# Adjacency in row blocks, block scales from Gram products, three blocks' degrees from fp32 matmuls

**Profile.** One profiled execution on the slowest core, in us unless ns is written; L12 is line 12 of the kernel. 1 busy time (PEld: TensorE's weight loads), 2 busy tenths in 40 slices (PEclk: granted clock), 3 DMA queues, 4 the chain that ended last, 5 costly groups with the idle time before them and its releaser, 6 DMA issues.

```text
span 110.2 us, 3094 instructions; the slowest of 8 cores (109.0 to 110.2 us)
## 1 busy us (share of the span) xinstructions
PE 88.4 (80%) x1266; PEld 75.0 (68%) x1266; DVE 66.0 (60%) x242; ACT 41.7 (38%) x89; POOL 33.5 (30%) x47
## 2 busy tenths in 40 slices
PE   0006899996275595999999999699979999999991
PEld 0001486895230183999999994587659999999990
DVE  1094999854999827996646787431238854433221
ACT  6007899908000690243210135563735523320000
POOL 2003979999999408000000010610320000000000
PEclk9999999999655555569999999999999999999999
DMA  0999997290000000000000000000000000001111
GB/s 16 253 285 324 327 303 281 69 311 4 6 0 0 3 0 0 6 0 0 0 6 0 9 0 0 0 9 0 0 0 6 0 6 0 0 6 48 48 54 48
DMA packets 4190, 6.69 MB, mean 61 GB/s; under 512 B 464, under 2 KB 2768, under 8 KB 4176
## 3 DMA queue, kind: packets, MB, share of 16 engines
q1 hardware_dynamic: 4176, 6.49, 19.5%
HBM read 5.96 MB, written 0.52 MB: 59 GB/s over the span
## 4 chain that ended last, share of the span: by engine, by line
PE 56%; DVE 12%; ACT 12%; POOL 7%; DMA 6%; issue 2%; SPq 1%; POOLq 0%; DVEq 0%; ACTq 0%
PE psY L432 9%; PE psT L432 8%; PE psT L430 8%; PE psT L429 8%; PE psY L429 8%; PE psY L430 8%; DMA A<-in_adj_dram 6%; POOL ATh L222 5%; ACT absA L277 4%; DVE ATl L656 3%; POOL A L209 2%; ACT Zh L290 2%; ACT HV L295 2%; DVE Zl L687 1%; ACT xn L270 1%
## 5 line engine op out<-in xcount | busy, mean ns | idle before, releaser
L432 PE MATMUL psY<-Zl,ATh 128*128 128x128 f16 x148 | 28.2, 229 | 2.9 <-DVE Zl L687 2.9
L429 PE MATMUL psY<-Zh,ATh 128*128 128x128 f16 x148 | 28.3, 229 | 0.7 <-ACT Zh L290 0.7
L430 PE MATMUL psY<-Zh,ATl 128*128 128x128 f16 x148 | 28.4, 229 | 0.0
L429 PE MATMUL psT<-Zh,ATh 128*128 128x128 f16 x148 | 27.6, 226 | 0.0
L430 PE MATMUL psT<-Zh,ATl 128*128 128x128 f16 x148 | 27.5, 226 | 0.0
L432 PE MATMUL psT<-Zl,ATh 128*128 128x128 f16 x148 | 27.5, 226 | 0.0
L432 PEld LDWEIGHTS psY<-Zl,ATh 128*128 128x128 f16 x148 | 15.2, 103 | 3.9 <-DVE Zl L687 3.9
L429 PEld LDWEIGHTS psY<-Zh,ATh 128*128 128x128 f16 x148 | 15.1, 102 | 2.3 <-ACT Zh L290 1.9
L290 ACT ACTIVATE Zh<-R,zrow 128x128 f16<-128x128 f32 x24 | 9.5, 401 | 18.1 <-DVE R L894 10.4
L430 PEld LDWEIGHTS psY<-Zh,ATl 128*128 128x128 f16 x148 | 15.2, 103 | 0.2
L429 PEld LDWEIGHTS psT<-Zh,ATh 128*128 128x128 f16 x148 | 15.1, 102 | 0.0
(11 more groups left out here) (175 smaller groups left out, 178.7 us busy)
## 6 DMA issues: line engine op xcount, KB each, us to landing
A<-in_adj_dram SPq DMA_DIRECT2D x8, 512.0 KB, 10.4
x_in<-in_x_dram SPq DMA_DIRECT2D x2, 256.0 KB, 4.6
D<-in_adj_dram SPq DMA_DIRECT2D x8, 64.0 KB, 14.3
out_dram<-result SPq DMA_DIRECT2D x8, 64.0 KB, 1.6
w_in<-in_L_gnn_weight_dram SPq DMA_DIRECT2D x1, 448.0 KB, 16.0
w_in<-in_L_gnn_Ws_dram SPq DMA_DIRECT2D x1, 192.0 KB, 4.5
bias_b<-in_L_gnn_bias_dram SPq DMA_DIRECT2D x1, 64.0 KB, 15.5
```

The costliest lines, as they stand in the source:

```text
L429: nc.tensor.matmul(y_tile(p, t), h, z[:, k, :], start=first and k == ks[0], stop=False)
L430: nc.tensor.matmul(y_tile(p, t), l, z[:, k, :], start=False, stop=False)
L432: last = nc.tensor.matmul(y_tile(p, t), h, zl[:, k, :], start=False, stop=(k == M - 1 and (p != 2 or t % 2 == 1)))
```

**Old kernel.**

| | before |
|---|---|
| time, median of 3 runs | 112.04 us (111.94 to 113.0) |
| time of the profiled execution | 112.01 us |
| span of that execution, slowest core | 110.2 us (cores 109.0 to 110.2) |
| mean granted TensorE clock, by core | 0.905 to 0.907 of full |
| busy: PE, DVE, ACT, POOL | 88.4, 66.0, 41.7, 33.5 us |
| chain that ended last | PE 56%, DVE 12%, ACT 12%, POOL 7%, DMA 6% |

**Reference program.**

```
deg  = (adj without its diagonal).sum(axis=1);  dinv = deg > 0 ? 1/sqrt(deg) : 0
L    = -dinv[:, None] * (adj without its diagonal) * dinv[None, :]
h    = relu(layernorm(x))
T1   = L h;  T2 = 2 L T1 - h
x    = x + h Ws[0] + T1 Ws[1] + T2 Ws[2] + bias
h    = relu(layernorm(x))
out  = x + h V[0] + sum over k=1..3 of adj^k h (V[k] + V[3+k])
```

**Modification.** The adjacency comes untransposed in blocks of 128 target rows (each held with the source node on the partitions), with one power-of-two scale for a whole block, put back where the product leaves PSUM. The scale comes from the diagonal of the block's Gram product, taken on TensorE from the upper halves of the fp32 words, a maximum on VectorE, and a matmul with ones. ScalarE makes the high part and VectorE the low part; GpSimd only copies diagonal blocks with a zeroed diagonal. Degrees of blocks 0 to 4 come from the split parts, those of blocks 5 to 7 from fp32 matmuls with the unsplit block; the low parts of blocks 5 to 7, and the high part of block 7, are made after the operand of product 0. The maximum over all nodes becomes a sum by one matmul. The output of each product has 8 places in PSUM in place of 4.

```diff
-            for k in range(M):
-                sp.dma_start(A32[:, k, :], adj_t[k]).then_inc(adj_landed[k], 16)
+            for r in range(1, M):
+                sp.dma_start(A32[:, r, :, :].rearrange("p k i -> p (k i)"), adj_t[r]).then_inc(adj_landed[r], 16)
...
-                    nc.gpsimd.tensor_scalar(ATh[:, j, :], A32[:, j, :], ascale[:, j:j + 1], 1.0, ALU.mult,
-                                            ALU.mult).then_inc(at_hi, 1)
...
+            zero_hi(2)
+            zero_exact(5)
+            zero_lo(2)
...
+            for r in EXACT:
+                zero_hi(r)
+                zero_lo(r)
...
+            def adjacency_hi(r):
+                act.wait_ge(adj_landed[r], 16)
+                act.wait_ge(scaled, batch_of(r) + 1)
+                nc.scalar.activation(ATh[:, r, :, :], A32[:, r, :, :], ACT.Copy,
+                                     scale=scale[:, slot(r):slot(r) + 1]).then_inc(at_hi, 1)
...
+            for a in range(2):
+                act.wait_ge(g_done, (a + 1) * Q)
+                nc.scalar.activation(G[:, a * Q:(a + 1) * Q, :].rearrange("p t f -> p (t f)"), psW[a][:, :], ACT.Copy,
+                                     scale=wback0[:, :]).then_inc(g_copied, 1)
...
+            adjacency_hi(M - 1)
...
+            def gram_of(blocks, ps):
+                for i, b in enumerate(blocks):
+                    last = nc.tensor.matmul(ps, upper_half(b), upper_half(b), start=(i == 0), stop=(i == len(blocks) - 1))
+                return last
...
+            def exact_degrees(r):
+                pe.wait_ge(adj_landed[r], 16)
+                others = [k for k in range(M) if k != r]
+                for k in others:
+                    nc.tensor.matmul(deg_ps[:, r:r + 1], A32[:, r, k, :], ones_up[:, :], start=(k == others[0]), stop=False)
+                pe.wait_ge(zd_exact, EXACT.index(r) + 1)
+                nc.tensor.matmul(deg_ps[:, r:r + 1], AZ32[:, EXACT.index(r), :], ones_up[:, :], start=False,
+                                 stop=True).then_inc(degrees, 1)
...
+            adjacency_gram(2)
+            batch_total(2)
+            adjacency_gram(3)
+            split_degrees(0)
+            adjacency_gram(4)
+            batch_total(3)
+            adjacency_gram(5)
+            split_degrees(1)
+            exact_degrees(5)
+            adjacency_gram(6)
+            batch_total(4)
+            split_degrees(2)
+            exact_degrees(6)
+            adjacency_gram(7)
+            split_degrees(3)
+            batch_total(5)
+            exact_degrees(7)
+            split_degrees(4)
...
+            for t in tiles(0):
+                first_products(t)
             pe.wait_ge(hT_lo, 2)
+            for t in tiles(1):
+                first_products(t)
             pe.wait_ge(f_col, 1)
-            to_one_row(psY[0], fcolp[:, :].bitcast(BF16)[:, 1:2], ident_bf, f_row_ps)
-            keep_clock_up(psY[1], WARM[5])
-            pe.wait_ge(f_row, 1)
-            to_partitions(psY[0], ones_rows_bf[0:1, :], frow_max[:, :].bitcast(BF16)[:, 1:2], 1, f_bc_ps)
-            keep_clock_up(psY[1], WARM[6])
+            nc.tensor.matmul(f_ps, ones_bf[:, :], squares_bf[:, 1:2, 1], start=True, stop=True).then_inc(f_sum, 1)
+            second_products(0)
+            second_products(1)
+            keep_clock_up(psT[1], 2)
...
+            product(0, 2, range(M))
+            product(0, 3, range(M))
+            pe.wait_ge(hw_copied, 1)
+            second_products(2)
+            pe.wait_ge(hw_copied, 2)
+            second_products(3)
+            product(0, 4, range(M))
+            product(0, 5, range(M))
+            pe.wait_ge(b_cols, 1)
+            nc.tensor.matmul(psT[0][0:5, 0:P], upper_half(bcolp[:, :]), ident_bf[:, :], start=True,
+                             stop=True).then_inc(b_row_ps, 1)
+            product(0, 6, range(Q))
...
+            for k in range(M):
+                dve.wait_ge(z_hi, z_ready(0, k))
+                split_lo(0, k, G[:, k, :], zw0[:, k:k + 1])
+            for r in EXACT:
+                adjacency_lo(r)
...
+            nc.vector.tensor_scalar(zrow1[:, :], dinv[:, :], c1[:, :], None, ALU.mult).then_inc(z_scale, 1)
+            n_c1 = step(inverse_power(c1inv[:, :], c1[:, :], 0))
+            for t in range(3, 6):
+                first_sum(t)
+            for t in range(3):
+                first_lo(t)
```

More of the change, by code:

```diff
@@ L38 @@
 H_SCALE = 2.0 ** 11
+ONES_SCALE = 2.0 ** 30
+ROW_ROOT = 32.5
 EPS = 1e-5
+SCALE_FIELD = 189
+BATCHES = ((0, 1), (2,), (3,), (4, 5), (6, 7), (8,))
 def build(nc, x, adj_t, w0, bias, w1, out):
@@ L106, in build @@
[L106 to L111, removed]
+        gmax = sb("gmax", [P, M + 1])
+        gmax_bf = gmax[:, :].bitcast(BF16).rearrange("p (m h) -> p m h", h=2)
+        gpow, scale, back = (sb(n, [P, M + 1]) for n in "gpow scale back".split())
@@ new lines, in build @@
+        deg_back = sb("deg_back", [P, M])
+        root_in, root, positive, rinv0, rinv, d0, d1, d2, dp, dinv, drho, dr2 = (
+            sb(n, [P, M]) for n in "root_in root positive rinv0 rinv d0 d1 d2 dp dinv drho dr2".split())
+        zw0, zrow1, alpha0, alpha1, ev2, ev3, ev4 = (
+            sb(n, [P, M]) for n in "zw0 zrow1 alpha0 alpha1 ev2 ev3 ev4".split())
+        squares = sb("squares", [P, 5])
+        squares_bf = squares[:, :].bitcast(BF16).rearrange("p (m h) -> p m h", h=2)
+        fpow, frinv = sb("fpow", [P, 1]), sb("frinv", [P, 1])
@@ new lines, in build @@
+        (w0_landed, w1_landed, bias_landed, out_landed, consts, ident_made, dve_step, w0_ready, w1_ready,
+         gram, gram_max, total, scaled, at_hi, at_lo, zd_hi, zd_lo, zd_exact,
+         ln_var, ln_sd, ln_shift, xn_act, xn_pool, xn_dve, xT_done, hT_hi, hT_lo,
+         w_hi, w_lo, w1_scaled, g_done, hw_done, hw_copied, g_copied, degrees, root_in_ready, root_ready, f_col, f_sum, z_scale,
+         b_squares, b_roots, b_cols, b_row_ps, b_row, b_bc_ps, b_bound_read,
+         z_hi, z_lo, y_done, r_made, r0_done, xb_done, x2_done, hv_ps, hv_copied, xv_made,
+         result_made) = (sem(n) for n in """w0_landed w1_landed bias_landed out_landed consts ident_made dve_step w0_ready
+         w1_ready gram gram_max total scaled at_hi at_lo zd_hi zd_lo zd_exact
+         ln_var ln_sd ln_shift xn_act xn_pool xn_dve xT_done hT_hi hT_lo
+         w_hi w_lo w1_scaled g_done hw_done hw_copied g_copied degrees root_in_ready root_ready f_col f_sum z_scale
+         b_squares b_roots b_cols b_row_ps b_row b_bc_ps b_bound_read
+         z_hi z_lo y_done r_made r0_done xb_done x2_done hv_ps hv_copied xv_made result_made""".split())
@@ new lines, in _ @@
+            pool.wait_ge(w0_ready, 1)
+            nc.gpsimd.tensor_scalar(wcat[0][:, 0, :], wcat[0][:, 0, :], 2.0, 1.0, ALU.mult, ALU.mult).then_inc(w0_ready, 1)
+            pool.wait_ge(ln_shift, 1)
+            for t in (2, 3, 6, 7):
+                nc.gpsimd.tensor_scalar(xn[:, t, :], x_in[:, t, :], rstd[:, t:t + 1], shift[:, t:t + 1],
+                                        ALU.mult, ALU.add).then_inc(xn_pool, 1)
+            zero_hi(0)
+            zero_lo(0)
+            zero_hi(1)
+            zero_lo(1)
@@ L236, in _ @@
                                         bias_b[:, :].unsqueeze(1).broadcast_to([P, Q, F]), ALU.add).then_inc(xb_done, 1)
[L238 to L245, removed]
             for a in range(2):
+                pool.wait_ge(hw_copied, 2 * (a + 1))
+                pool.wait_ge(xb_done, a + 1)
                 nc.gpsimd.tensor_tensor(R0[:, a * Q:(a + 1) * Q, :], xb[:, a * Q:(a + 1) * Q, :],
@@ L327, in _ @@
+            weights_hi(0, scale[:, 0:1])
+            normalise(0, x_in, (0, 1, 4, 5))
+            adjacency_hi(1)
+            transposed_hi(0, psW[2])
+            adjacency_hi(2)
+            transposed_hi(1, psW[3])
+            for r in range(3, M - 1):
+                adjacency_hi(r)
             act.wait_ge(root_in_ready, 1)
             nc.scalar.activation(root[:, :], root_in[:, :], ACT.Sqrt).then_inc(root_ready, 1)
+            for a in range(2):
+                act.wait_ge(g_done, (a + 1) * Q)
+                nc.scalar.activation(G[:, a * Q:(a + 1) * Q, :].rearrange("p t f -> p (t f)"), psW[a][:, :], ACT.Copy,
+                                     scale=wback0[:, :]).then_inc(g_copied, 1)
@@ L356, in _ @@
                 if t == 2:
-                    transposed_hi(3, psW[1])
+                    transposed_hi(3, psW[0])
                 act.wait_ge(hv_copied, t + 1)
-                split_hi(2, t, HV[:, t, 0, :], zw1)
-            for p, scale in ((3, zrow2), (4, zrow3)):
+                split_hi(2, t, HV[:, t, 0, :], c2[:, :])
+            for p, s in ((3, c3), (4, c4)):
                 for t in range(M):
-                    sums_hi(p, t, scale)
+                    act.wait_ge(r_made, r_count(p - 1, t))
+                    split_hi(p, t, R[:, t, :], s[:, :])
         @block.tensor
@@ L369, in norm_transposes, with gram_bank, adjacency_gram, batch_total @@
                 last.then_inc(xT_done, 1)
```

(264 more changed lines are left out.)

506 lines of the change are left out of this document (199 added, 307 removed).

**Forecast.** Bound ahead of product 0: a chain through GpSimd, ScalarE and VectorE making both parts of the adjacency. Earlier start 4, wait 1.3, clock 5, less 3 for later work: about 7.5 us off, giving 104.5 us, range 99.5 to 110.

**Outcome.** Run time went up by 1.8%.

The changed kernel took 114.32 us (median of 4 runs, 114.14 to 114.49) against 112.47 us before (111.94 to 113.0): 1.0176 times as long, with a 95% interval of 1.0135 to 1.0217. It is slower by 1.8%, where 104.5 us was forecast. The profiled execution took 114.14 us; its slowest core, core 1, spans 112.4 us where the core shown of before spans 110.2.

A forecast was written before the change was run, and what follows sets the result against it.

The forecast's parts named there:

- The step that failed: Ahead of product 0: degrees end at 29.6 us, with waits at 30.5, and product 0 starts at about 34.5, 4 us earlier.
- The fp32 matmuls: On TensorE ahead of product 0: 24 fp32 matmuls take 6.4 us, at the 0.26 us of a transpose.
- The start of the sum: TensorE's work ahead of product 0 was counted from the end of the transposes, at 15.35 us.
- Waits and small steps between TensorE and VectorE: Ahead of the last degree: 1 us of waits, moving the end of the degrees from 29.6 to 30.5 us.
- Gram products and one-column sums: On TensorE ahead of product 0: 48 Gram matmuls take 4.9 us and 80 one-column matmuls 2.9 us.
- From the degrees to product 0: Degrees at 30.5 us, then 3.5 us to the operand's scale in place of 5.0; product 0 at about 34.5.
- TensorE is busier just before it, so I expect the full clock: In product 0: full clock expected, so the 10.5 us of half rate shrink by about 5.
- the 6.3 of clock and wait together: In product 0: about 5 us off from the full clock and 1.3 us from the wait that disappears.
- The charge of 3 us: Later products with the weights, and VectorE's chain of bounds and low parts between products 0 and 1, cost about 3 us.
- The forecast of the slower case: Degrees only near 35 us, product 0 at half clock, product 1 delayed by three low parts: about 114 us; chance slower 0.11.
- That GpSimd's pass and three low parts leave the path: Ahead of product 0: the change takes these off the chain through GpSimd, ScalarE and VectorE, but loads TensorE.
- The low clock ahead of product 0: Behind TensorE's idle time the granted clock is 0.50, matmuls about 103 ns each; Gram matmuls were priced at that rate.

**Why the prediction was wrong.**

The main cause of the slowdown is the 24 fp32 matmuls that sum the degrees of three blocks. They take 10.3 us on TensorE, 0.427 us each, and nothing else runs there meanwhile; the first product waits behind them. With the same 24 matmuls reading only the upper halves of the words (bf16, under 1 us in all) the kernel took 105.79 us in place of 114.32 (0.944 of the kernel before in place of 1.018), and product 0 started at 33.1 us in place of 42.6.

- **The step that failed: degrees at 30.5 us and product 0 at about 34.5, 4 us earlier.** The degrees came at 37.8 us, and product 0 started 4.1 us later than before, an error of 8.1 us in a sum of 7.5. Five terms make it up. The fp32 matmuls were priced at 6.4 us by the 0.26 us of an fp32 transpose, and took 10.3: +3.9. The start of the sum was the end of the transposes in the kernel before, 15.35 us; they ended at 18.07: +2.7. Their tiles came later because VectorE's last layer-norm step ended at 13.94 us against 11.87 (in its new order VectorE first waits 2.86 us for the first Gram product, ahead of the second half of its layer-norm sums), and GpSimd now makes four tiles in 2.79 us. No run tried this by itself. Waits and small steps between TensorE and VectorE took 2.2 us, not 1: +1.2. Gram products and one-column sums came out 0.5 us cheaper together: -0.5. From the degrees to product 0 it took 4.8 us, not 4: +0.8. The scale came 3.3 us after the degrees, where 3.5 was forecast; TensorE then needed 1.4 us more to reach product 0, as products with the weights and two dummy matmuls still lay ahead of it.

```profile
10.44 0.42 DVE L710 TENSOR_REDUCE gmax<-psT 128x2 f32<-128x256 f32 x1 [2.86 <-PE psT L402]
13.77 0.17 DVE L672 SCALAR_TENSOR_TENSOR shift<-moments,rstd 128x8 f32<-128x8 f32 x1
14.03 2.79 POOL L244 TENSOR_SCALAR xn<-x_in,rstd,shift 128x128 f32<-128x128 f32 x4 [5.54 <-DVE shift L672]
```

- **An fp32 matmul is not priced by an fp32 transpose.** The transposes at the same rate took 0.24 us each (8 in 1.95 us), the fp32 matmuls 0.427, at the same 128 by 128 weights and with only one column to compute. A Gram matmul in bf16 with 128 columns took 0.11, a 16-bit matmul with one column 0.026. The Trainium skill, "FP8 and Floating Point Precision", section "TensorE Precision Notes", says that a true fp32 matmul takes four passes through the array. The trace agrees if the bf16 matmul of 128 columns is the measure (0.427 against 0.11); against the 16-bit matmul of the same form the factor is 16.
- **"TensorE is busier just before it, so I expect the full clock": right, and worth less.** Product 0 ran with its matmuls 0.055 us apart from the start. It took 13.1 us in place of 16.65, so it gave 3.5 us, not the 6.3 of clock and wait together, partly because the later products with the weights (1.3 us) and the Gram product of the second weights (0.2 us) now lie in it.
- **The charge of 3 us for the later products with the weights and for the chain between products 0 and 1** was of the right kind: beside those 1.3 us, product 1 took 1.5 us longer, waiting for a scale that passes through the bounds and then for its low parts. In the sum, all behind the start of product 0 came to 1.8 us gained where 3.3 were forecast. Later products kept their times, within 0.2 us.
- **The forecast of the slower case** named degrees near 35 us and 114 us in all, and the time fell there, in part by luck: the half clock ahead of product 0 and the late operand of product 1 came true, but product 0 did not stay at the low clock, and TensorE did not wait for VectorE much (2.4 us in all for the maxima of the Gram products); it was busy, and the degrees came at 37.8 us.
- **That GpSimd's pass and three low parts leave the path is worth something** was right, and hidden by the price paid for it. With all eight blocks split ahead of product 0 and no fp32 sums the kernel took 109.80 us, so the new scheme alone is about 2% faster than before; with the degree sums of three blocks from cheap bf16 matmuls, which round, it is 5.6% faster.

The low clock ahead of product 0 is the strongest rival. It was no error of the forecast, which priced the Gram matmuls at the low rate, but it costs time. Dummy matmuls in an early wait brought the changed kernel to 111.13 us, 0.994 of before, and product 0 started 2.7 us earlier. They double the rate up to the first fp32 block and no further, since the clock falls there. So the low clock is worth some 3 us, enough by itself to undo the net loss of 1.8%, and the fp32 sums some 8 us: with these gone and the slowest core still at the low rate, the kernel took 0.944 of before where the changed one took 1.018. The two are not independent, as the fp32 sums are themselves slower at the low clock; with 16-bit sums and dummies together the kernel took 104.34 us, so there the dummies brought 1.4 us.

**What to carry to other kernels.**

Moving work off VectorE and GpSimd to an engine that idles pays only as far as its idle time goes: add up the new work in the rate that the engine has in that stretch, and find a row of the same form, not only of the same type, for its price. A one-column matmul in fp32 cost 16 times one in 16 bits here (0.427 against 0.026 us), so two 16-bit parts, or one where rounding is allowed, are cheaper on TensorE than the undivided word. An early clock helps only as far as it is kept: 3 us here, until it fell.

**What the runs showed of the hardware.**

- One-column matmuls with 128 by 128 weights: 0.026 us each in 16 bits (7 from 28.54 to 28.72 us), 0.427 in fp32, at the same low rate. The Trainium skill, "TensorE: Matmul & The Clock Gate", section "Weight-path perf modes — Fast Weight Load (FWL) and DoubleRow", says that the fast load of weights is for types other than fp32. The trace agrees in kind, with a factor of 16; how much of it is the load of the weights no run shows.
- The granted clock fell in an fp32 sum, while TensorE was busy. On core 6 of the changed kernel the records show no gap from 25.3 us on; the clock was 1.00 from 25 to 26 us and 0.55 in the next microsecond, in the second fp32 sum:

```profile
25.00:26.00 1.00, 0.69 (x19) 0.70 (x19) 1.00 (x2) 0.00 (x0) 0.00 (x0) 1.00 0.00 0
26.00:27.00 1.00, 1.00 (x7) 1.00 (x7) 0.79 (x3) 0.08 (x1) 0.49 (x2) 0.55 0.00 0
```

- Cores of one execution differ in this: core 6 ran its first fp32 sum at the high rate (14 records in 1.70 us, core 1 in 3.12) and its span was 109.5 us against 112.4 us. And as long as no fall of the clock is on record, the granted clock reads 1.00 even where the matmuls are spaced for the lower rate (on core 1 0.11 us apart until 41.5 us), so a mean of 1.000 over a core's span is no sign of a fast core: the five cores that read it here spanned 111.7 to 112.4 us, the other three 109.5 to 110.6.
